# Two graph layers on 50,000 nodes: stage loads issued one stage ahead, and two steps reordered

**Trace summary.** One profiled execution on the slowest core, in us unless ns is written; L12 is line 12 of the kernel. 1 busy time (PEld: TensorE's weight loads), 2 busy tenths in 40 slices (PEclk: granted clock), 3 DMA queues, 4 the chain that ended last, 5 costly groups with the idle time before them and its releaser, 6 DMA issues. The chain is left out here.

```text
span 3235.1 us, 58691 instructions
## 1 busy us (share of the span) xinstructions
PE 2627.2 (81%) x18015; PEld 2287.8 (71%) x18015; DVE 2461.4 (76%) x6899; ACT 1626.4 (50%) x3553; POOL 1609.4 (50%) x1491
## 2 busy tenths in 40 slices
PE   6888844568500029999999989999999999999999
PEld 2666634543200029999999879999999999999998
DVE  8777768869834636666666578888888888888887
ACT  1766625644433514444444355555555555555554
POOL 3777737337788753333333044444444444444443
PEclk7999977989855559999999989999999999999999
DMA  4878747959356932222222133333232233333232
GB/s 100 248 240 240 242 100 229 293 146 100 61 110 138 203 63 74 80 80 80 80 80 80 49 101 90 93 96 95 89 95 92 89 95 95 90 92 95 88 94 68
DMA packets 313535, 377.98 MB, mean 117 GB/s; under 512 B 104218, under 2 KB 244323, under 8 KB 311847
## 3 DMA queue, kind: packets, MB, share of 16 engines
q1 hardware_dynamic: 233190, 263.67, 26.8%
q0 software_dynamic: 80224, 112.94, 16.3%
HBM read 302.17 MB, written 207.16 MB: 157 GB/s over the span
## 5 line engine op out<-in xcount | busy, mean ns | idle before, releaser
L1823 POOL DMA_INDIRECT u_gb<-GS,u_idx x391 | 396.0, 1013 | 773.1 <-ACT u_gb L1913 706.3
L1981 PE MATMUL u_O_ps<-low,u_uT_hi 128*128 128x256 f32 x3128 | 428.7, 279 | 0.0
L1960 PE MATMUL u_U_ps<-low,u_hT_hi 128*128 128x512 f32 x1564 | 428.4, 396 | 0.0
L1544 POOL DMA_INDIRECT m_xin<-Xfull,m_idx x196 | 200.1, 1021 | 420.4 <-ACT m_xn L1665 357.9
L1981 PEld LDWEIGHTS u_O_ps<-low,u_uT_hi 128*128 128x128 f32 x3128 | 393.2, 188 | 0.0
L1933 ACT ACTIVATE u_xn<-u_xt,u_nmr,u_rstd 128x256 f32<-128x256 f32 x391 | 214.1, 595 | 337.4 <-DVE u_nmr L1863 337.4
L1960 PEld LDWEIGHTS u_U_ps<-low,u_hT_hi 128*128 128x128 f32 x1564 | 294.3, 188 | 71.9
L1881 DVE SCALAR_TENSOR_TENSOR u_uT_lo<-u_uT_ps,u_uT_hi 128x512 fp32r<-128x512 f32 x391 | 251.9, 686 | 85.8 <-ACT u_uT_hi L1939 79.3
L1939 ACT ACTIVATE u_uT_hi<-u_uT_ps 128x512 fp32r<-128x512 f32 x391 | 212.4, 596 | 150.3 <-PE u_uT_ps L1971 145.9
L1913 ACT ACTIVATE u_gb<-ub1r 128x512 f32<-128x512 f32 x391 | 225.6, 624 | 94.8 <-DVE u_ua L1893 84.6
L1960 PE MATMUL u_U_ps<-low,u_hT_lo 128*128 128x512 f32 x782 | 263.8, 418 | 2.5 <-DVE u_hT_lo L1875 2.5
(11 more groups left out here) (366 smaller groups left out, 6895.6 us busy)
## 6 DMA issues: line engine op xcount, KB each, us to landing
u_xt<-Xfull SPq DMA_DIRECT2D x195, 256.0 KB
out_dram<-u_ot SPq DMA_DIRECT2D x195, 256.0 KB, 2.7
Xfull<-in_x SPq DMA_DIRECT2D x78, 510.0 KB
R<-b_acc SPq DMA_DIRECT2D x98, 256.0 KB, 2.5
GS<-m_gs SPq DMA_DIRECT2D x49, 512.0 KB, 4.3
F<-b_high SPq DMA_DIRECT2D x49, 260.0 KB, 4.2
b_fring<-by_dst SPq DMA_DIRECT2D x49, 256.0 KB, 3.8
H<-b_h SPq DMA_DIRECT2D x49, 256.0 KB, 3.6
```

The lines of the kernel that those rows point to most:

```text
L1544: pool.indirect_dma_start(out=xin[:, s, j, q, :], out_offset=None, in_=Xfull, in_offset=bass.IndirectOffsetOnAxis(ap=idx[:, s, j, q:q + 1] ...
L1823: pool.indirect_dma_start(out=gb[:, s, j, :], out_offset=None, in_=GS, in_offset=bass.IndirectOffsetOnAxis(ap=idx[:, s, j:j + 1], axis=0), ...
L1960: mm = pe.matmul(U_ps[j][:, :], hT[h_part][:, k, j * P:(j + 1) * P], uw1[w_part][:, k, :], start=((w_part, h_part) == PARTS[0] and k == 0) ...
L1981: mm = pe.matmul(O_ps[:, j * D:(j + 1) * D], uT[u_part][:, j, m, :], uw2[w_part][:, m, :], start=((w_part, u_part) == PARTS[0] and m == 0) ...
```

**Starting point.**

| what | value |
|---|---|
| time, median of 3 runs | 3235.43 us (3235.14 to 3238.24) |
| profiled execution, time | 3236.87 us |
| its span | 3235.1 us |
| PE busy | 2627.2 us (81%) |
| DVE busy | 2461.4 us (76%) |
| ACT busy | 1626.4 us (50%) |
| POOL busy | 1609.4 us (50%) |

**Reference program.**

```python
h = relu(layernorm(x)); x = x + gat(h)            # two layers, 4 heads, softmax over each destination's edges
h = relu(layernorm(x))                            # x: 50000 x 256
hid  = relu(concat(h[src], h[dst], attr) @ mW1 + mb1)      # 12500 x 512
agg  = segment_sum(hid @ mW2 + mb2, src)
u    = relu(concat(h, agg) @ uW1 + ub1)
x    = x + h + u @ uW2 + ub2
```

**Modification.** The loads of a block's first data are issued at the end of the block before: the metadata of the sorted edges at the end of the sort (after its scattered rows have landed), the first four groups of rows and keys at the end of layer 2, and the first four node tiles at the end of the messages. The tiles and semaphores concerned move to the outer scope. In layer 1 TensorE runs the product of pair T-3 ahead of the turning of pair T. GpSimd fetches the crossing sums ahead of the writes of the last two pairs. In the message stage VectorE scales ahead of making indices.

```diff
@@ sort, SyncE, at its end
                     sp.wait_ge(w_in, W_LOADS)
+                    for s in range(RING):
+                        sp.wait_ge(row_out[s], 16 * len(range(s, TILES, RING)))
+                    for a, b in ((0, SPREAD), (SPREAD, P)):
+                        sp.dma_start(meta[a:b, :, :], sorted_rows[a:b, :, SC:XROW]).then_inc(meta_in, 16)
@@ layers 1 and 2, SyncE, at its start
-                    for a, b in ((0, SPREAD), (SPREAD, P)):
-                        sp.dma_start(meta[a:b, :, :], sorted_rows[a:b, :, SC:XROW]).then_inc(meta_in, 16)
-
@@ layers 1 and 2, SyncE, at its end
+                    sp.wait_ge(row_out, 16 * TILES)
+                    for g in range(UN):
+                        sp.dma_start(rows[:, g, :, :], by_src[g * G + 1:(g + 1) * G + 1, :].rearrange("(j p) w -> p j w", p=P)).then_inc(rows_in[g], 16)
+                        with nc.allow_non_contiguous_dma(reason="the sources alone, of rows"):
+                            sp.dma_start(keys[:, g, :], by_src[g * G:(g + 1) * G + 1, 0:1].rearrange("e o -> o e")).then_inc(rows_in[g], 16)
@@ layer 2, GpSimd
                     for G_ in range(PAIRS):
+                        if G_ == PAIRS - 2:
+                            fetch_sums(R2, q_out, 1)
                         write_x1(G_)
...
-                    fetch_sums(R2, q_out, 1)
                     pool.wait_ge(xf_made, 1)
@@ layer 1, TensorE
                     for T in range(PAIRS + 3):
+                        if T >= 3:
+                            products(T - 3)
                         if T < PAIRS:
                             turn(T)
-                        if T >= 3:
-                            products(T - 3)
@@ messages, SyncE
                     def load(g, s, i):
-                        if reached(g, UN):
-                            sp.wait_ge(att_made, g - UN + 1)
-                            sp.wait_ge(flagged, g - UN + 1)
+                        if not reached(g, UN):
+                            return
+                        sp.wait_ge(att_made, g - UN + 1)
+                        sp.wait_ge(flagged, g - UN + 1)
...
                     pipelined(sp, [(load, 0), (store, 9)], GROUPS)
+                    for g in range(UN):
+                        sp.dma_start(xt[:, g, :, :], Xfull[g * NT * P:(g + 1) * NT * P, :].rearrange("(j p) d -> p j d", p=P)).then_inc(x_in_d[g], 16)
@@ messages, VectorE
-                    pipelined(dve, [(prepare, 1), (scale, 5), (stats, 4), ...
+                    pipelined(dve, [(scale, 5), (prepare, 1), (stats, 4), ...
@@ update, SyncE
                     def load(g, s, i):
-                        if reached(g, UN):
-                            sp.wait_ge(res_made, g - UN + 1)
+                        if not reached(g, UN):
+                            return
+                        sp.wait_ge(res_made, g - UN + 1)
```

More of the change, by code:

```diff
@@ L166, in build @@
         copied = sem("x_copied")
+        meta = fb("meta", [P, TILES, HEADS + 2])
+        meta_in = sem("meta_in")
+        sorted_rows = by_dst.rearrange("(p t) w -> p t w", t=TILES)
         with ExitStack() as c:
@@ L641, in build @@
         mw1, mw2, uw1, uw2 = (split[name] for name, _, _ in WEIGHTS)
+        rows = sb("m_rows", [P, UN, GT, ROW], I32)
+        keys = sb("m_keys", [1, UN, G + 1], I32)
+        rows_in = [sem(f"rows_in{s}") for s in range(UN)]
         with ExitStack() as c:
@@ L659, in build @@
             FR = 4
-            meta = t_("meta", [P, TILES, HEADS + 2])
             srci = t_("srci", [P, TILES], I32)
@@ L722, in build @@
             C_ps = ps("C")
-            (meta_in, consts, flat_made, v_made, shifted, key_row, diag_made0, flags_made, flags_turned, idx_made,
+            (consts, flat_made, v_made, shifted, key_row, diag_made0, flags_made, flags_turned, idx_made,
              top_local, top_turned, top_scanned, top_back, diff_made, exp_made, sum_local, sum_turned, sum_scanned, sum_back,
              found_in, weights_done) = (sm(n) for n in (
-                 "meta_in", "consts", "flat_made", "v_made", "shifted", "key_row", "diag_made0", "flags_made", "flags_turned",
+                 "consts", "flat_made", "v_made", "shifted", "key_row", "diag_made0", "flags_made", "flags_turned",
                  "idx_made", "top_local", "top_turned", "top_scanned", "top_back", "diff_made", "exp_made", "sum_local",
@@ L754, in build @@
                 "r2_ready", "f2_even", "mw1e_in", "mw1e_hi", "hi_made", "lo_made", "fix_low"))
-            sorted_rows = by_dst.rearrange("(p t) w -> p t w", t=TILES)
             h1_rows = H1.rearrange("(p t) w -> p t w", t=TILES)
@@ L1470, in build @@
         end_phase()
+        NT = 2
+        xt = sb("u_xt", [P, UN, NT, D])
+        x_in_d = [sem(f"xt_in{s}") for s in range(UN)]
         with ExitStack() as c:
@@ L1480, in sm @@
                 return phase_sem("m_" + name)
-            rows = t("rows", [P, UN, GT, ROW], I32)
-            keys = t("keys", [1, UN, G + 1], I32)
             ones_r = t("ones_r", [1, P], F32R)
@@ L1506, in build @@
             gs_ps = [ps(f"gs_ps{j}") for j in range(GT)]
-            rows_in, x_in, stored = ([sm(f"{n}{s}") for s in range(UN)] for n in ("rows_in", "x_in", "stored"))
+            x_in, stored = ([sm(f"{n}{s}") for s in range(UN)] for n in ("x_in", "stored"))
             (idx_made, stats_made, root_made, normed, turned, hT_made, attT_made, hid_summed, hid_made, msg_summed, msg_made,
@@ L1642, in _ @@
                     dve.drain()
-                    pipelined(dve, [(prepare, 1), (scale, 5), (stats, 4), (split_att, 4), (flags, 4), (scan, 7), (lo_agg, 7), (lo_hid, 6), (evac_att, 5),
+                    pipelined(dve, [(scale, 5), (prepare, 1), (stats, 4), (split_att, 4), (flags, 4), (scan, 7), (lo_agg, 7), (lo_hid, 6), (evac_att, 5),
                                     (lo_h, 5), (add_bias, 8)], GROUPS)
@@ L1749, in build @@
         end_phase()
-        NT = 2
         STEPS = (NODE_TILES + NT - 1) // NT
@@ L1764, in build @@
             idx = t("idx", [P, UN, NT], I32)
-            xt = t("xt", [P, UN, NT, D])
             gb = t("gb", [P, UN, NT, HIDDEN])
@@ L1781, in build @@
             O_ps = ps("O_ps")
-            x_in, gs_in, stored = ([sm(f"{n}{s}") for s in range(UN)] for n in ("x_in", "gs_in", "stored"))
+            gs_in, stored = ([sm(f"{n}{s}") for s in range(UN)] for n in ("gs_in", "stored"))
             (idx_made, filled, stats_made, root_made, normed, res_made, turned, hT_made, u_summed, u_made, u_turned, uT_made,
@@ L1796, in load @@
                     def load(g, s, i):
-                        if reached(g, UN):
-                            sp.wait_ge(res_made, g - UN + 1)
+                        if not reached(g, UN):
+                            return
+                        sp.wait_ge(res_made, g - UN + 1)
                         if tiles(g) == NT:
-                            sp.dma_start(xt[:, s, :, :], Xfull[bass.ds(g * (NT * P), NT * P), :].rearrange("(j p) d -> p j d", p=P)).then_inc(x_in[s], 16)
+                            sp.dma_start(xt[:, s, :, :], Xfull[bass.ds(g * (NT * P), NT * P), :].rearrange("(j p) d -> p j d", p=P)).then_inc(x_in_d[s], 16)
                         else:
-                            sp.dma_start(xt[0:LAST_ROWS, s, 0, :], Xfull[g * NT * P:N_NODES, :]).then_inc(x_in[s], 16)
+                            sp.dma_start(xt[0:LAST_ROWS, s, 0, :], Xfull[g * NT * P:N_NODES, :]).then_inc(x_in_d[s], 16)
                     def store(g, s, i):
@@ L1849, in stats @@
                         n = tiles(g)
-                        dve.wait_ge(x_in[s], 16 * i + 16)
+                        dve.wait_ge(x_in_d[s], 16 * i + 16)
                         for j in range(n):
```

**Outcome.** The kernel now needs 1.8% less time.

The kernel after the change takes 3178.56 us (median, 3177.03 to 3181.32) against 3235.28 us beside it: a ratio of 0.9824, with an interval of 0.9806 to 0.9841. The gain of 57 us lies outside the predicted range, on the fast side. The profiled executions have spans of 3235.1 and 3176.6 us, so 58.5 us are to be found in the two traces.

A forecast was written before the change was run, and what follows sets the result against it. Stages run one after another with differing bounds; layer 1's pairs were taken as DMA-bound at 3.37 us. Gains of 12 + 4.4 + 5 + 2.5 + 2 = 26 us gave 3209.5 us, range 3198 to 3219.

The forecast's parts named there:

- that ring: Layer 1: PE's wait, turn, older product, ACT's copy and DVE's low part set 3.66 us a pair; product first removes 0.46 us.
- the next bound: Layer 1: DMA engines, 0.92 busy, hold a pair at 3.37 us; 0.29 us x about 40 steady pairs, 12 us gained.
- that bound: Layer 1: DVE's own work would allow 3.20 us a pair; the estimate used the DMA engines' 3.37 us.
- The metadata: Edge from sort to layer 1: the barrier waits for SP's 6.73 us of issuing; DVE's use comes about 2 us sooner, not 11.
- the two long stretches bound by TensorE: The two long PE-bound stretches stay as they are; no gain was counted there.
- Layer 2's end and the messages' start: Last correction follows the last write, 4.4 us sooner; scaling ahead of the index step, 5 us taken at PE.
- The update's edge: Start of the update: tile loads go out before the last edge, first statistics come 2.5 us sooner.
- The way to a slower kernel: Layer 1: one-pair ring of 3.9 us loses about 10 us, barrier 6.7, against 12 elsewhere: 3240 us; slower 0.02.

**Why the forecast of 26 us fell short of 57.**

**The main cause of the outcome is layer 1's order of two steps on TensorE.** With the product of the older pair put ahead of the turning of the next, and nothing else changed, the kernel took 3207.4 us against 3237.1: 29.7 of the 57 us. Before, TensorE waited for VectorE's low part, turned a pair, and then ran the older product; ScalarE's copy waited for that product, 1.33 us a pair, and VectorE for the copy. With the product first, ScalarE's wait is 0.27 us, VectorE waits for nobody, and its busy share in 520 to 620 us goes from 82.4 to 94.1%. The rest of the 57 us is 8.4 us at the edge behind the sort, 8.6 in the update, and smaller sums.

- **Layer 1: the mechanism was right, the size was not.** The forecast saw that ring open, and then allowed a pair only 3.37 us, because the DMA engines were busy at a share of 0.92 with 293 GB/s, and took that for the next bound: 0.29 us times 40 pairs, 12 us. That step failed: the stretch came 29.5 us shorter. After the change the same engines moved 335 GB/s, and with one more store in each pair up to 362, at shares of 1.00 and 1.03; only with that extra store did VectorE wait for loads, 19.4 us in 120. Scaled from 293 GB/s at 0.92, a share of 1.00 would have been 318. The share is no ruler on which 1.00 is the end. The Trainium skill's page "Perfetto Trace Analysis", section "Identifying the Most-Contended Engine", says that for DMA HBM utilization (throughput as a share of the memory's peak) is to be read in place of occupancy, since the 16 engines make occupancy misleading; these traces agree, as a share of 0.92 had 24% more throughput above it (293 to 362 GB/s). What bounds a pair now is VectorE. The forecast had that bound too, 3.20 us from 3.66 less the 0.46 of idling, and set it aside; the steady pairs took 3.1 to 3.3.
- **Layer 1, the first pairs: missed altogether.** Until about 520 us TensorE's granted clock was still at its lower level, 1.2 GHz, and there the old ring took 5.29 us a pair, not 3.66, with the turn in it at 1.08 us in place of 0.63. With the product first, such a pair at that clock took 3.03 us. The three steps from the first low part to the fourth went from 13.6 to 9.1 us, the 45 behind them from 3.63 to 3.08 us each on average (3.1 to 3.3 while steady, and 1.9 to 2.8 in the last six): 4.5 and 25.0 us, which together make up the 29.5 us of the layer. Of the 4.5 us, 1.6 to 1.9 go with the moment at which the clock rose: in four other kernels with the old order the three steps took 11.7 to 12.0 us, as only one pair met the lower level.
- **The metadata: 2 us were forecast, 8.4 came.** The forecast said that the barrier waits for SyncE's 6.73 us of issuing. That step failed: the barrier waits for GpSimd, whose drain at the end of the sort takes 7.83 us in all eight kernels. The drain and SyncE's issue start at the same event, the landing of the last scattered row, 2 us before VectorE's last step; SyncE is through 0.7 us before GpSimd, and VectorE idles 6.5 us at that barrier with the issue or without it. With this load alone moved, the sort's last step and the metadata's first use were 9.7 us apart instead of 17.9.
- **The update: 0 us were forecast, 8.6 came.** The forecast said that the two long stretches bound by TensorE stay as they are. No step of theirs moved, but this step of the forecast failed too: the tiles moved, and with them the start of the weights and of the product operands. With the tiles alone moved, loads and order left, the output products ran from first to last in 1338.3 us against 1347.0. With two unused tiles of 64 and 96 bytes, which give the same starts modulo 256, it was 1338.5.
- **Layer 2's end and the messages' start: nearly right.** Forecast were 4.4 and 5 us, and 3.2 and 4.2 came. The correction's wait of 4.65 us went, as forecast, but two of GpSimd's last writes took some 0.4 us longer each, and why isn't shown. The scaling came 6.3 us sooner, and part of it was given back, as TensorE then waited 4.05 instead of 2.01 us for a low part, which stood behind the fifth group's index step and its wait of 4.32 us for rows and keys. Six kernels with the old order at these two edges took 23.8 to 25.0 and 37.3 to 38.3 us there, two with the new one 20.5 to 21.0 and 32.7 to 33.1, so both gains are clear of the scatter.
- **The update's edge: 2.5 us were forecast, 1.0 came.** The first statistics start 2.3 us sooner, and then VectorE waits 1.59 us for a gather, where it had waited 0.24. Six kernels without the early loads took 24.2 to 25.7 us from the last store to the first output product, two with them 23.8, so as little as 0.4 us may be theirs.

The way to a slower kernel that the forecast named, a ring of one pair through the product ahead of the turn with 3.9 us a pair, did not occur: the steady pairs took 3.1 to 3.3.

The sum of the differences: 17.5 us too little in layer 1, 6.4 at the metadata, 8.6 in the update, 3.5 too much at the other three edges, and 3.6 that came off in stretches where nothing was forecast and no cause was found. That is 32.6 us beside the 25.9 that were forecast, and 58.5 together. Of the 3.6, the sort's 1.5 is no effect of the change: with the two steps of layer 1 swapped alone the sort ended 1.0 us earlier too, and over the eight kernels it ended between 444.7 and 446.6 us.

Open is what within 256 bytes makes the update faster. Unmoved, the stretch took 1347.0 us. Moved by 32 bytes in the operands alone it took 1349.7, by 64 in weights and operands (with 2,304 more for both) 1345.8, by 64 in the weights and 160 in the operands 1338.5, and by these with kilobytes more 1338.3 and 1338.4. That excludes a rule with a period of 64 bytes, by which 64 and 160 would be the same as none and 32. The results go with the distance from weights to operands: unchanged in the first and third (1347.0 and 1345.8), 32 bytes longer in the second (1349.7), 96 longer modulo 256 in the others (1338.3 to 1338.5). Whether it is that distance, the operands' start alone, or the start of the tiles that other engines use, which moved along, was not tried. Nor were the moves at layer 2's end, the messages and the update's edge run by themselves; what is said on them is read from the traces.

**What to carry to other kernels.**

Where an engine runs a step that others wait for behind one that nobody waits for yet, trace the ring through both and swap them: the price of the old order also rises with a slow clock (here from 3.66 to 5.29 us a pair). Don't cap a forecast by the DMA share of the old pace unless some engine is seen to wait for a transfer. Before charging a barrier with new work, find which engine arrives there last. And when a change moves allocations, compare the median of the same product in stretches that it did not mean to touch, for a few ns times thousands of products is as much as an edge.

**What the chip showed that was not expected.**

- A TensorE product's time changed when the weights and the update's tiles were moved: the 256-wide output product had medians of 276, 280 and 283 ns, the 512-wide one of 392, 394 and 396, with the same instructions and a granted clock of 1.00. Over the update's 196 steps that is a spread of 11 us (1338.3 to 1349.7).
- The DMA share went above 1 (1.03 with 362 GB/s over 20 us, 1.02 with 355 GB/s over 120).
- The barrier between the sort and layer 1 holds VectorE 6.5 us after its last step, as GpSimd's drain takes 7.83 us there, and SyncE's issuing of 6.65 to 6.73 us passed in its shade: VectorE idled 6.50 us without it, and 6.46 and 6.61 with it.
